# Pairwise products through TensorE: passes of 264 columns, one bank each, against passes of 352 columns over three banks

## The edit

Steps 2 to 14 send their products in two phases, one for each half of the outputs. A phase fills three banks, with two blocks of 176 columns in each, by passes of 352 columns; the relu of a pair of rows reads three blocks. For this the four rows of a step are paired (0, 2) and (1, 3) instead of (0, 1) and (2, 3), and inner is laid out row by row. Steps 0, 1 and 15 keep units. Scores 9 and 10 follow unit (11, 2) instead of (12, 1); the last field is turned behind unit (0, 1) instead of (0, 0); pool set 0 comes behind scores 11 to 13 instead of ahead; the sums of the early stage are spread, and inverted, at step 14 instead of 12, and VectorE's work behind its loop is put in another order. Cut to the core:

```diff
-SET_AHEAD_OF_SCORES, SET_BEHIND_SCORES = {(14, 0): 0, (15, 0): 2}, {(14, 1): 1}
-SCORES_AT = {(4, 1): (0, 1, 2), (7, 1): (3, 4, 5), (10, 1): (6, 7, 8), (12, 1): (9, 10),
+SET_AHEAD_OF_SCORES, SET_BEHIND_SCORES = {(15, 0): 2}, {(14, 0): 0, (14, 1): 1}
+SCORES_AT = {(4, 1): (0, 1, 2), (7, 1): (3, 4, 5), (10, 1): (6, 7, 8), (11, 2): (9, 10),
...
+LAST_TURNED_AT = (0, 1)
+SPLIT_STEPS = (0, 1, STEPS - 1)
+BLOCK = 2 * HALF // 3
+BLOCKS = 3 * DUOS
+BANK_BLOCKS = 2
+X_BANKS = BLOCKS // BANK_BLOCKS
...
-        inner = sb("inner", [P, SLOTS, SIDES, QUADS, HALF])
+        inner = sb("inner", [P, SLOTS, QUADS, SIDES, HALF])
...
+        def halves_of(n, u):
+            return divmod(u, SIDES) if n in SPLIT_STEPS else divmod(u, DUOS)[::-1]
+
+        def rels_through(n, a):
+            return UNITS * n + (SIDES * (a + 1) if n in SPLIT_STEPS else UNITS - DUOS + a + 1)
...
+            def wide_unit(n, u):
+
+                p, second = divmod(u, DUOS)
+                if u == 0:
+                    pe.wait_ge(inner_ready, inner_count(n))
+                for b in range(X_BANKS - 1, X_BANKS) if second else range(X_BANKS - 1):
+                    if n - 1 in SPLIT_STEPS:
+                        if b == 0:
+                            pe.wait_ge(rel_ready, UNITS * n - 1 + p)
+                    elif b < DUOS:
+                        pe.wait_ge(rel_ready, UNITS * (n - 1) + DUOS * p + b + 1)
+                    for j in range(PAIR_ROWS):
+                        mm = pe.matmul(x_blocks[HALF_P * j:HALF_P * (j + 1), phase_blocks(p, BANK_BLOCKS * b, BANK_BLOCKS), 0:BLOCK],
+                                       attn_w_t[:, HALF_P * p:HALF_P * (p + 1)],
+                                       flat(inner[:, :, :, :, :],
+                                            (n % SLOTS * QUADS + DUOS * j) * SIDES * HALF + BANK_BLOCKS * BLOCK * b,
+                                            [[SLOTS * QUADS * SIDES * HALF, P], [BLOCK, BANK_BLOCKS], [1, BLOCK]]),
+                                       start=True, stop=True)
+                mm.then_inc(x_ready, 1)
...
                     if (n, u) in SET_BEHIND_SCORES:
+                        if SET_BEHIND_SCORES[n, u] == SUMS_WITH_SET:
+                            pe.wait_ge(pool_read, SUMS_WITH_SET)
+                            spread_sums(0)
                         pool_set(SET_BEHIND_SCORES[n, u])
-                    if n == EARLY_FOLD_AT - 1 and u == 1:
-                        spread_sums(0)
...
             for n in range(2, STEPS):
-                if n == EARLY_FOLD_AT + 1:
-                    invert_sums(0)
                 products(n)
...
+            row_max(MIDDLE)
             pool_weigh(0)
-            row_max(MIDDLE)
             pool_sum(0)
-            pool_weigh(1)
             fold(MIDDLE)
+            pool_weigh(SUMS_WITH_SET)
+            add_parts(STAGES[LATE][0], (0,))
+            invert_sums(0)
             pool_sum(1)
-            add_parts(STAGES[LATE][0], (0,))
             add_parts(STAGES[LATE][0], (1,))
             pool_weigh(2)
```

More of the change, by code:

```diff
@@ L64 @@
 EARLY_MAX_AT, EARLY_FOLD_AT = 12, 13
+SUMS_WITH_SET = 1
 EXP_AT = {(11, 0): EARLY, (14, 0): MIDDLE, (15, 0): LATE}
@@ L146, in build @@
         x_ps = banks[:, 0:S_BANK, :].rearrange("p (g h) n -> p g h n", h=SIDES)
+        x_blocks = banks[:, :, :].rearrange("p b (k n) -> p (b k) n", k=BANK_BLOCKS)
         s_ps = banks[:, S_BANK, :]
@@ L236, in pool_ps, with sums_ps @@
             return s_ps if k < EARLY_SETS else x_ps[:, L1_GROUP, 0, :] if k == EARLY_SETS else m_ps
+        def sums_ps(g):
+            m0, m1 = steps_summed(g)
+            n = QUADS * (m1 - m0)
+            return s_ps[:, BANKF - n:BANKF] if g == 0 else scores_ps(SUMMED[g][1])[:, QUADS * m0:QUADS * m1]
         def steps_summed(g):
@@ L243, in build, with group_of, phase_blocks @@
         RELS_BY_SCALAR = UNITS * STEPS - 1
-        L1_GROUP, SPREAD_GROUPS = (UNITS * STEPS - 3) % X_GROUPS, tuple((UNITS * STEPS - k) % X_GROUPS for k in (1, 2, 3))
+        def group_of(at):
+            return (SPLIT_STEPS[1] * UNITS + UNITS - 1 - at if at < UNITS * SLOTS else X_GROUPS - 1 - at) % X_GROUPS
+        L1_GROUP, SPREAD_GROUPS = group_of(UNITS * STEPS - 3), tuple(group_of(UNITS * STEPS - k) for k in (1, 2, 3))
+        def phase_blocks(p, b, n):
+            at = BLOCKS * (SIDES - 1 - p) + b
+            return slice(at, at + n)
+        def halves_of(n, u):
+            return divmod(u, SIDES) if n in SPLIT_STEPS else divmod(u, DUOS)[::-1]
+        def rels_through(n, a):
+            return UNITS * n + (SIDES * (a + 1) if n in SPLIT_STEPS else UNITS - DUOS + a + 1)
         def spread_ps(r):
@@ L279, in load_band @@
                     sp.dma_start(band[r * SIDE:(r + 1) * SIDE, m0:m1, r, :],
-                                 flat(band_dram, (STRIP * (r // PAIR_ROWS) + PAIR_ROWS * m0 + r % PAIR_ROWS) * BAND,
+                                 flat(band_dram, (STRIP * (r % DUOS) + PAIR_ROWS * m0 + r // DUOS) * BAND,
                                       [[WIDE, SIDE], [PAIR_ROWS * BAND, m1 - m0], [1, FIELDS]])
@@ L297, in _ @@
                 for r in range(QUADS):
-                    row = STRIP * (r // PAIR_ROWS) + PAIR_ROWS * n + r % PAIR_ROWS
+                    row = STRIP * (r % DUOS) + PAIR_ROWS * n + r // DUOS
                     sp.dma_start(band[r * SIDE:(r + 1) * SIDE, n, r, :], attn_lines[LATE % 2][row:row + 1, 0:SIDE, 0:FIELDS]
@@ L348, in unit @@
                     pe.wait_ge(inner_ready, inner_count(n))
-                if at >= X_GROUPS:
+                if n == STEPS - 1:
+                    pe.wait_ge(rel_ready, (UNITS * n - DUOS, UNITS * n, UNITS * n, UNITS * n + 1)[u])
+                elif at >= X_GROUPS:
                     pe.wait_ge(rel_ready, at - X_GROUPS + 1)
@@ L355, in unit @@
                     for j in range(PAIR_ROWS):
-                        mm = pe.matmul(x_ps[HALF_P * j:HALF_P * (j + 1), at % X_GROUPS, h, 0:HALF],
+                        mm = pe.matmul(x_ps[HALF_P * j:HALF_P * (j + 1), group_of(at), h, 0:HALF],
                                        attn_w_t[:, HALF_P * p:HALF_P * (p + 1)],
-                                       inner[:, n % SLOTS, h, PAIR_ROWS * a + j, :], start=True, stop=True)
+                                       inner[:, n % SLOTS, DUOS * j + a, h, :], start=True, stop=True)
                     if at == UNITS * STEPS - 1 and h == 0:
                         mm.then_inc(x_ready, 1)
+                mm.then_inc(x_ready, 1)
[16 more added lines that the diff above has]
+                                       start=True, stop=True)
                 mm.then_inc(x_ready, 1)
@@ L408, in spread_sums @@
                 at = slice(QUADS * m0, QUADS * m1)
-                pe.matmul(scores_ps(last)[:, at], ones[:, :], own_sums[:, at], start=True, stop=True).then_inc(sums_done, 1)
+                pe.matmul(sums_ps(g), ones[:, :], own_sums[:, at], start=True, stop=True).then_inc(sums_done, 1)
             def turn_opening(i):
@@ L437, in pool_set @@
                     pe.wait_ge(rel_by_vector, 1)
-                elif k == 0 or k > EARLY_SETS:
-                    pe.wait_ge(inv_ready, 1 if k == 0 else 2)
+                elif k > EARLY_SETS:
+                    pe.wait_ge(inv_ready, 2)
+                elif k == 0:
+                    pe.wait_ge(max_ready, SIDES * (EARLY + 1))
+                    pe.wait_ge(exp_done, EXPS[EARLY])
                 else:
                     pe.wait_ge(pool_read, k)
+                if k == SUMS_WITH_SET + 1:
+                    pe.wait_ge(inv_ready, 1)
                 if k == 0:
@@ L482, in _ @@
                 for u in range(UNITS):
-                    unit(n, u)
-                    if n == 0 and u == 0:
+                    if n in SPLIT_STEPS:
+                        unit(n, u)
+                    else:
+                        wide_unit(n, u)
+                    if (n, u) == LAST_TURNED_AT:
                         turn_last()
@@ L548, in copy_opening @@
                 act.wait_ge(turned, i + 1)
-                act.activation(flat(e_t[:, :, :], i * OPEN_ROWS, [[ROWS * WIDE, P], [1, OPEN_ROWS]]), s_ps[:, 0:OPEN_ROWS],
-                               ACT.Copy).then_inc(fields_copied, 1)
+                act.activation(flat(e_t[:, :, :], i * WIDE, [[ROWS * WIDE, P], [DUOS * WIDE, PAIR_ROWS], [1, WIDE]]),
+                               s_ps[:, 0:OPEN_ROWS].rearrange("p (j w) -> p j w", w=WIDE), ACT.Copy).then_inc(fields_copied, 1)
             def copy_last():
@@ L566, in relu @@
             def relu(n, u):
-                a, p = divmod(u, SIDES)
+                a, p = halves_of(n, u)
                 c = DUOS * n + a
@@ L581, in relu @@
                         act.wait_ge(x_ready, at + h + 1)
-                        act.activation(rel[:, n % SLOTS, a, p, of, :], x_ps[:, at % X_GROUPS, of, 0:HALF], ACT.Relu,
+                        act.activation(rel[:, n % SLOTS, a, p, of, :], x_ps[:, group_of(at), of, 0:HALF], ACT.Relu,
```

(58 more changed lines are left out.)

## What the kernel has to compute

```python
row, col = np.triu_indices(33, k=1)
inner = x[:, row] * x[:, col]
fm = jax.nn.relu(jnp.einsum('bpd,ad->bpa', inner, attn_W) + attn_b)
scores = jnp.einsum('ba,bpa->bp', gnn_feature, fm)
attn = jax.nn.softmax(scores, axis=1)
attn_output = jnp.einsum('bp,bpd->bd', attn, inner) * 100.0
z = jnp.concatenate([gnn_feature, attn_output], axis=1)
h = jnp.concatenate([z, gnn_feature], axis=1)
h = jnp.maximum(h @ W_top1 + b_top1, 0.0)
h = jnp.maximum(h @ W_top2 + b_top2, 0.0)
y = h @ W_top3
```

## Where the time went without the edit

| what | value |
|---|---|
| time of three runs | 96.54 us median (95.56 to 96.56) |
| the profiled execution | 96.42 us; span of the slowest core 94.6 us, of the others 92.8 to 93.6 us |
| granted TensorE clock | 1.00 on the slowest core |
| busy of 94.6 us | TensorE 87.7, VectorE 80.0, ScalarE 58.7, GpSimd 39.5 |
| L356, products | 512 passes of 264 columns (two for each matmul of the program) |
| L585, relu | 60 of 0.791 us |
| L661, fm | 30 of 0.799 us |
| chain that ended last | TensorE 71% (L356 alone 52%), VectorE 13% |

### Profiler output for the unedited kernel

The page is one execution under the profiler, slowest core; times in us unless marked ns, Lnnn a source line. Parts: engine busy times, 40 slices in busy tenths (PEclk is TensorE's granted clock), DMA queues, the critical chain, the costliest instruction groups (busy, mean ns, idle before and its releaser), DMA issues.

```text
span 94.6 us, 1980 instructions; the slowest of 8 cores (92.8 to 94.6 us)
## 1 busy us (share of the span) xinstructions
PE 87.7 (93%) x786; PEld 54.5 (58%) x786; DVE 80.0 (85%) x133; ACT 58.7 (62%) x96; POOL 39.5 (42%) x31
## 2 busy tenths in 40 slices
PE   3959959899999999999999999899999999999991
PEld 3944525465655666556666556456655655465870
DVE  0769299999999999999999799977997768979921
ACT  6004098698893898856889938993882782830020
POOL 2678325898996397993566400082000000000000
PEclk9999999999999999999999999999999999999999
DMA  1111201001201010011001069231510030200000
GB/s 13 37 43 42 55 0 35 0 28 28 55 0 31 3 31 0 28 33 29 19 12 28 0 195 383 81 72 27 50 18 0 0 50 12 27 5 2 7 0 0
DMA packets 4328, 3.50 MB, mean 37 GB/s; under 512 B 2812, under 2 KB 3580, under 8 KB 4320
## 3 DMA queue, kind: packets, MB, share of 16 engines
q1 hardware_dynamic: 3712, 2.20, 9.9%
q0 software_dynamic: 608, 1.18, 4.6%
HBM read 3.01 MB, written 0.35 MB: 36 GB/s over the span
## 4 chain that ended last, share of the span: by engine, by line
PE 71%; DVE 13%; issue 4%; DMA 4%; ACT 2%; another core or an unknown queue 2%; DVEq 0%; ACTq 0%
PE banks L356 52%; PE banks L393 8%; DVE inner L644 7%; PE banks L447 4%; DMA open_rows<-in_table,idx 2%; PE banks L430 2%; DMA idx_in<-in_ids 2%; DVE last_pooled L735 2%; ACT attn_lines L598 1%; PE banks L387 1%; PE banks L501 1%; PE banks L534 1%; ACT rel L585 1%; PE banks L466 1%
## 5 line engine op out<-in xcount | busy, mean ns | idle before, releaser
L356 PE MATMUL banks<-inner,params 128*64 128x264 f32 x512 | 60.4, 389 | 1.1 <-DVE inner L644 0.7
L585 ACT ACTIVATE rel<-banks,shift,size 128x528 f32<-128x528 f32 x60 | 47.0, 791 | 15.0 <-PE banks L356 12.2
L356 PEld LDWEIGHTS banks<-inner,params 128*64 128x64 f32 x512 | 35.5, 137 | 23.0 <-DVE inner L644 2.4
L644 DVE TENSOR_TENSOR inner<-e_t 128x1056 f32<-128x1056 f32 (+1 forms) x36 | 39.1, 1127 | 1.0 <-ACT e_t L563 0.9
L314 POOL DMA_INDIRECT rows<-in_table,idx x16 | 27.3, 1707 | 13.5 <-ACT rel L585 11.8
L661 DVE SCALAR_TENSOR_TENSOR fm<-rel,turn_sign 128x528 f32<-128x528 f32 x30 | 22.9, 799 | 0.9 <-ACT rel L585 0.9
L393 PE MATMUL banks<-fm,diag 128*32 128x264 f32 x120 | 7.9, 391 | 0.1
L472 PE MATMUL banks<-ident 128*128 128x128 f32 x30 | 5.7, 348 | 1.5 <-POOL ident L309 1.5
L339 POOL TENSOR_TENSOR w_gnn<-w 128x512 f32<-128x512 f32 x1 | 2.7, 2674 | 8.6 <-DMA head<-in_head_rows 8.6
L472 PEld LDWEIGHTS banks<-ident 128*128 128x128 f32 x30 | 5.1, 255 | 1.9 <-POOL ident L309 1.5
L598 ACT ACTIVATE attn_lines<-banks,neg_max 64x264 f32<-64x264 f32 x6 | 3.1, 513 | 4.1 <-DVE neg_max L681 4.0
(11 more groups left out here) (69 smaller groups left out, 46.0 us busy)
## 6 DMA issues: line engine op xcount, KB each, us to landing
w<-in_W_top SPq DMA_DIRECT2D x1, 768.0 KB, 6.1
w<-in_W_top SPq DMA_DIRECT2D x1, 512.0 KB, 7.4
rows<-in_table,idx POOLq DMA_INDIRECT x16, 3.3
band_scratch<-attn_lines SPq DMA_DIRECT2D x2, 110.2 KB
band<-band_scratch SPq DMA_DIRECT2D x4, 37.1 KB, 2.8
head<-in_head_rows SPq DMA_DIRECT2D x1, 128.0 KB, 8.2
band_scratch<-attn_lines SPq DMA_DIRECT2D x2, 61.2 KB
params<-in_attn_params SPq DMA_DIRECT2D x1, 98.0 KB, 3.2
```

Source lines behind the costliest of these rows:

```text
L356: mm = pe.matmul(x_ps[HALF_P * j:HALF_P * (j + 1), at % X_GROUPS, h, 0:HALF], attn_w_t[:, HALF_P * p:HALF_P * (p + 1)], inner[:, n % SLOTS ...
L585: act.activation(rel[:, n % SLOTS, a, p, :, :], x_ps[:, at % X_GROUPS, :, 0:HALF], ACT.Relu, bias=shift[:, p, c:c + 1], scale=size[:, p, c ...
L644: dve.tensor_tensor(inner[:, n % SLOTS, h, q0:q0 + nq, :].rearrange("p q (i k) -> p q i k", k=HALF_HOPS), flat(e_t[:, :, :], at, [[ROWS * ...
```

## On the chip

The kernel now needs 1.4% more time.

The changed kernel takes 97.97 us (median of five runs) against 96.54 us before. The ratio is 1.014 with a 95% interval of 1.0077 to 1.0202: slower by 0.8 to 2.0%, and above the range that was given.

The account below looks back on a forecast made before the run. TensorE was taken to set the pace from step 5 to the last scores. Passes -0.25, stall -0.4 and tail +0.9 summed to +0.25 us, giving 96.8 us, range 95.5 to 97.4 us.

Parts of the forecast that it names:

- Passes of 352 columns save little, 0.2 to 0.3 us in all.: TensorE's products, step 5 to the last scores: about 2.8 ns a pass saved, 22 ns a step, 0.2 to 0.3 us.
- The stall of 0.41 us before step 12 is filled.: Before step 12 TensorE idles until ScalarE returns a buffer; the 16 passes of scores 9 and 10 fill that, 0.4 us.
- These gains reach the end, -0.65 us in the sum.: With TensorE setting the pace to the last scores, the pass saving (-0.25 us) and filled stall (-0.4 us) count in full.
- The tail waits about 0.9 us more, because the reciprocal and the reduction stand between the two sums of step 14.: Scores 14 wait about 1.0 us for both halves of step 14, 0.9 more than before, all on the path to the end.
- The other outcome that the prediction priced, 95.4 us: Reciprocal and reduction slip into VectorE's idle time, tail free, passes lose more fixed cost; faster by over 1%, chance 0.15.

## Review

### Why the prediction was wrong

The forecast was no change that counts, 96.8 us with a range of 95.5 to 97.4; measured were 97.97 us, slower by 1.4% (0.8 to 2.0%).

The main cause of the outcome is the new order of work at the end. With that order put back on TensorE and VectorE, and the wide passes, the new row pairs and the sooner scores kept, the kernel took 96.19 us, 0.9983 of the kernel before (0.9947 to 1.0019), and the time from the first scores to the last matmul fell from 66.16 to 65.0 us, where it was before the change. That is the whole 1.16 us that the traces show behind step 4. With the old order the wide passes cost nothing, but they make the new one dearer: with the new order kept and passes of 264 columns in all steps this time was 65.57 us, so 0.58 us belong to the new order with either kind of pass and 0.59 to the two together. What the measured 1.4% has beyond 1.16 us, some 0.2 us, lies within the interval; it is not explained.

- **Passes of 352 columns save little, 0.2 to 0.3 us in all.** Right in kind, too large. Three steps took 10.80 us in 72 passes against 10.83 us in 96. A pass cost 150.0 ns instead of 112.8, nearly the ratio of the columns: at 2.4 GHz, the granted clock, some 3.3 ns lie beyond the columns where 2.8 did before. Over 13 steps the saving is some 0.13 us.
- **The stall of 0.41 us before step 12 is filled.** Right: scores 9 and 10 run at 58.32 us on core 7 with no wait, and there is no stall behind them.
- **These gains reach the end, -0.65 us in the sum.** This step failed. The gains were made: 0.63 us on TensorE up to the start of pool set 1, the stall among them. But the sum took for granted that TensorE sets the pace up to the last scores, and had no term for pool set 0, which the change moves from ahead of scores 11 to 13 to behind them. Ahead of scores 13 VectorE sets the pace: it works without a gap, 3.69 us a step, and the sum for scores 13 is ready at 70.45 us, hardly sooner than before (70.6). Before, TensorE ran pool set 0 (0.87 us) in that time; now the set stands behind the scores, and TensorE waits 1.02 us, which uses up the gain and 0.39 us more. Putting only the set back ahead returned nothing (66.14 to 66.60 us from the first scores to the end): the wait fell to 0.16 us or less, but the early sums then waited 0.79 us for VectorE to weigh the set, and on six cores the set waited for its band to be loaded. With the new order kept and passes of 264 columns in all steps the wait was still there, 1.07 to 1.13 us, so the wide passes do not make it. An addition on GpSimd holds VectorE for 1.08 us on its way to this sum; the last section tells what that may be worth, which no run tried.
- **The tail waits about 0.9 us more, because the reciprocal and the reduction stand between the two sums of step 14.** Right in cause and near in size: 0.62 us at pool set 2 and 0.22 at scores 14 against 0.09 before, 0.75 more, where the starts of pool set 1 and scores 14 drift apart by 0.77 us. The second sum was ready at 78.30 us, some 2.6 us after the last product of step 14, where 2.8 were forecast. That pool set 2 waits for the inversion was missed, but by the chain that ended last it makes the tail no longer: scores 14 need the second sum, which was not ready before 78.30 us. With inversion and reduction moved ahead of both sums, into idle time of VectorE, 0.70 us came back. With passes of 264 columns in all steps 0.59 us came back, as the first rel then comes sooner; the wait needs the late rel and the order together.

So the gain and the loss of the sum were both near, the gain more by its total than by its terms, and the term that was missing is the wait at scores 13. With its 1.02 us the same sum gives -0.65 + 1.02 + 0.9 = +1.27 us, against 1.16 us in the traces. The other outcome that the prediction priced, 95.4 us, lay outside its own range.

The Trainium skill, page "PSUM — Partial Sum Buffer", section "Engine vs sequencer instructions", says that the queues of ScalarE, VectorE and GpSimd are strictly first in, first out, and that TensorE's matmuls start and complete in program order. The traces agree: scores 14 stood behind pool set 2 while that waited 0.62 us, and VectorE idled 1.67 us at a sum that waited for its rel, with the inversion behind it in its queue.

### What to carry to other kernels

Time saved on the busiest engine is worth something only up to the next point at which it meets another one: look there for who arrives last before adding the saving to the sum. When work is moved from ahead of such a point to behind it, it no longer fills the wait, and the whole chain of orders that was fitted to it has to be priced together; here one piece put back returned nothing, and all of it returned 1.16 us. A wait that an edit removes may have hidden a delay of the same engine: here 1.00 us of waiting for the early sums went, and 1.08 us of delay by GpSimd came out from under it. Short work whose input is ready belongs ahead of an operation that still waits for its own: that returned 0.70 us here.

### What was not expected of the hardware

VectorE and GpSimd hinder each other. Timeline of core 7 after:

```profile
58.92 2.42 POOL L365 TENSOR_TENSOR w_gnn<-w 128x512 f32<-128x512 f32 x1 [7.12 <-DMA head<-in_head_rows]
60.12 1.36 DVE L753 COPY attn_lines<-attn_lines 64x240 f32<-64x240 f32 x1
```

The copy takes 0.28 us at 73.43 us on the same core, 1.36 us while GpSimd adds the weights. On core 5 the addition fell on the pair of products instead, which took 3.50 us where 2.42 is usual, and on core 4 on a copy of 64x16, 1.23 us instead of 0.16: about 1.08 us in each place, once on each of the eight cores.

Before the change the same delay stands on five cores. On cores 0, 3 and 4 VectorE lost nothing to the addition, and idled about as long a moment later, until TensorE had the early sums; core 0 before:

```profile
63.30 0.38 DVE L706 RECIPROCAL inv_sum<-banks 128x36 f32<-128x36 f32 x1 [1.00 <-PE banks L409]
```

So the delay cost nothing there: on all eight cores this inversion begins 36.54 to 36.57 us after the first scores. The change moves the inversion to the end, the wait with it, and the delay, now on all eight cores, runs on without a gap into the sum that scores 13 wait for. An estimate from these rows: 1.08 us sooner, this sum would be ready at 69.4 us, as the last rel that it needs (68.20) allows, and scores 12 end at 69.48, so that nearly the whole wait of 1.02 us would go. No run moved the addition, so this is not shown.

The Trainium skill, page "SBUF — State Buffer", section "🔬 SBUF: two separate sides", calls the port pair of the two an exclusive lock: GpSimd's instruction, or one of VectorE's that needs the pair (two inputs in SBUF, or a mode that uses two ports), holds it for its whole length while the other blocks. The 1.08 us of extra time, the same on a copy as on a pair of products, agrees.
